# Retention's first turns prepared beside the experts, places and positions moved in the opening's step

## The edit

In the opening, `positions` of a group runs one step later, before attention, and `place` stands behind the weighted values; each scatter runs one step later. The weight splits inside the experts begin at page 2, not 12. The repeats of layer 1 become eight products of 256 columns inside the expert pages 5, 9, ..., 33, copied by ScalarE. Each engine's expert loop calls `between(engine, k)`, which runs parts of retention's start: constants at step 20, memsets at 20 to 24, the combining and normalizing of tiles 0 and 1 at steps 34 to 46, squares of tile 0 at 44, its transposes and high halves at 47. Gathers of a tile wait only for the pages its rows can lie in. The gate and the sum of the first tiles move from VectorE to GpSimd, and tile 0's six products are reordered. Some buffers move to a shared `room`.

```diff
-    SPLIT_AT = [12 + 2 * n for n in range(len(W_PARTS))]
+    SPLIT_AT = [2 + 2 * n for n in range(len(W_PARTS))]
+    LATE_AT = [5 + 4 * n for n in range(4 * B)]
...
-        def scattered_at(t): return LAST[group(t)] + PLACE + t - GROUPS[group(t)][0]
+        def scattered_at(t): return LAST[group(t)] + PLACE + 1 + t - GROUPS[group(t)][0]
...
# vector, opening
-            if k - PLACE in LAST:
-                place(LAST.index(k - PLACE))
             if 0 <= k - 4 < J:
                 modulated(k - 4)
...
             if 0 <= k - 2 < J:
                 weighted_value(k - 2)
+            if k - PLACE in LAST:
+                place(LAST.index(k - PLACE))
             if k - CHOOSE in LAST:
                 choose(LAST.index(k - CHOOSE))
...
# vector, experts
             if k - 1 in SPLIT_AT:
                 split_low(SPLIT_AT.index(k - 1))
+            between(v, k)
...
# scalar, experts
             nc.scalar.copy(flat(m["e_f"][i % 2][:]), EX(i)[:, 0:D]).then_inc(e_f.sem, 1)
+            if i in LATE_AT:
+                nc.scalar.copy(late_row(LATE_AT.index(i))[2], EX(i)[:, D:2 * D]).then_inc(late_kept, 1)
...
-        keep_wide(range(2 * B, 4 * B))
...
# tensor, opening
             if 0 <= k - 1 < J:
                 mix(k - 1)
+            if k - PLACE in LAST:
+                positions(LAST.index(k - PLACE))
...
-            if k - CHOOSE in LAST:
-                positions(LAST.index(k - CHOOSE))
...
# tensor, experts
+            if i - 2 in LATE_AT:
+                pe.wait_ge(late_kept, LATE_AT.index(i - 2) + 1)
             for c in range(KC):
                 last = nc.tensor.transpose(EX(i)[:, c * P:(c + 1) * P], m["xin"][i % AHEAD][:, c * P:(c + 1) * P], keep["ident"][:])
+            if i in LATE_AT:
+                n = LATE_AT.index(i)
+                if n == 0:
+                    pe.wait_ge(rows_ready, 2)
+                which, b, _ = late_row(n)
+                last = nc.tensor.matmul(EX(i)[:, D:2 * D], m["pick"][0:B, b, :], m["rows"][1][0:B, which, :], start=True, stop=True)
...
-        repeat_shifts(1)
-        repeat_gates(1)
+    def pages_by(t): return (2 * B * P * (LAST[group(t)] + 1) - E) // P + E
...
# retention
+    CONSTANTS_AT, ZERO_AT, SQUARES_AT = 20, 20, 44
+    EARLY = ((34, 0, 0), (35, 1, 0), (37, 0, 1), (38, 1, 1), (39, 2, 0), (40, 3, 0), (42, 4, 0), (45, 2, 1), (46, 3, 1))
...
# retention, gpsimd
-        for s, stored in enumerate(passed.stored):
-            pool.wait_ge(stored, 16 * len(range(s, NT, len(passed.stored))))
+        all_stored(pool, passed.pages_by(0))
         gather(0)
+        gather(1)
+        add_joined(0)
+        all_stored(pool, passed.pages_by(2))
+        gather(2, [0, 1])
+        layer_norm(0)
+        add_joined(1)
+        gather(2, [2, 3])
+        rms_norm(0)
+        layer_norm(1)
...
# retention, vector
+            for at, part, t in EARLY:
+                if k == at:
+                    (weigh_first, weigh_second, moments_of_x, scaled, modulated)[part](t)
+            return
         for s in slots:
-            for x in (m["S"][s], m["state"][s]):
-                nc.vector.memset(x[:], 0.0).then_inc(zeroed, 1)
-        combine_sequence(0)
-        moments_of_sequence(0)
-        combine_sequence(1)
-        v.wait_ge(passed.wide_copied, 3 * B)
-        scaled_sequence(0)
-        modulated(0, [0])
-        moments_of_sequence(1)
-        features_low(0, 0)
-        scaled_sequence(1)
-        modulated(0, [1])
-        features_low(0, 1)
-        combine_first(1)
-        moments_of_x(1)
-        scaled(1)
+            features_low(0, s)
...
# retention, scalar
-            front(0, [s])
-            features_high(0, s)
+        if k is not None:
+            if k == SQUARES_AT:
+                front(0)
+            if k == NT:
+                for s in slots:
+                    features_high(0, s)
+            return
+        weigh(2)
...
# retention, tensor
-        pe.wait_ge(passed.wide_copied, 4 * B)
-        features(0, 0)
-        pe.wait_ge(f_lo.sem, f_lo.now(0, 0))
-        inward(0, 0, 0)
-        features(0, 1)
-        for which in (2, 1):
-            inward(0, 0, which)
-        pe.wait_ge(f_lo.sem, f_lo.now(0, 1))
-        for which in (0, 2, 1):
-            inward(0, 1, which)
+        if k is not None:
+            if k == NT:
+                for s in slots:
+                    features(0, s)
+            return
+        for s in slots:
+            pe.wait_ge(f_lo.sem, f_lo.now(0, s))
+            inward(0, s, 0)
+        for s, which in ((0, 2), (1, 2), (0, 1), (1, 1)):
+            if s:
+                pe.wait_ge(passed.results.sem, passed.results.now(NT - 2 if which == 2 else NT - 1))
+            inward(0, s, which)
```

More of the change, by code:

```diff
@@ L147, in pair_slots @@
             self[name] = [[self.tile(f"{name}{s}_{x}", shape, F32R) for x in ("hi", "lo")] for s in range(n)]
-Handover = namedtuple("Handover", "results last_result wide_copied stored")
+Handover = namedtuple("Handover", "results products late_kept stored scattered pages_by")
 def flat(ap):
@@ L236, in build @@
         keep.pair("w_mlp_down", [HC, D])
+        keep.add("room", [4 * KC * 2 * B * P])
         keep.add("r2", [B, J, D])
@@ L242, in _ @@
                 def _(sp):
-                    first[0](sp)
+                    first[0](sp, second[0])
                     second[0](sp)
@@ L252, in _ @@
                 def _(v):
-                    first[2](v)
+                    first[2](v, second[2])
                     second[2](v)
@@ L257, in _ @@
                 def _(act):
-                    first[3](act)
+                    first[3](act, second[3])
                     second[3](act)
@@ L262, in _ @@
                 def _(pe):
-                    first[4](pe)
+                    first[4](pe, second[4])
                     second[4](pe)
@@ L409, in opening, with late_row @@
     wide_to = [flat(keep["gate_row0"][:, b]) for b in range(B)] + [flat(keep["mlp_shift_scale"][:, b]) for b in range(B)]
-    wide_to += [flat(keep["shift_scale"][:, b]) for b in range(B)] + [flat(keep["gate_row1"][:, b]) for b in range(B)]
+    def late_row(n):
+        half, b = n % 2, n // 2 % B
+        if n < 2 * B:
+            return SHIFTS[1] + half, b, keep["shift_scale"][:, b, half, :]
+        return GATES[1][half], b, keep["gate_row1"][:, b, half, :]
     def EX(i): return bank[i % 2]
@@ L417, in opening, with sync @@
     n_loaded = 2 * KC * (J // 2) + len(down_parts)
-    def sync(sp):
+    def sync(sp, between):
         sp.dma_start(m["c_col"][:], a["c"]).then_inc(c_in, 16)
@@ L455, in sync @@
             sp.dma_start(m["xin"][i % AHEAD][:], slot_in[i * P:(i + 1) * P, :]).then_inc(x_in[i % AHEAD], 16)
+            between(sp, i)
             if i - AHEAD - 4 >= 0:
@@ L508, in gpsimd, with vector @@
             scatter(t)
-    def vector(v):
+    def vector(v, between):
         step = Steps(v, Signal(v_steps, 0))
@@ L776, in vector, with scalar @@
                 split_low(SPLIT_AT.index(k - 1))
-    def scalar(act):
+            between(v, k)
+    def scalar(act, between):
         def copy_rows(l):
@@ L901, in scalar, with tensor @@
                 split_high(SPLIT_AT.index(k))
-        keep_wide(range(2 * B, 4 * B))
-    def tensor(pe):
+            between(act, k)
+    def tensor(pe, between):
         def mod_columns(l):
@@ L920, in mod_rows, with repeat_gates, repeat_shifts @@
                 last.then_inc(rows_done, 1)
-        def repeat_gates(l):
-            pe.wait_ge(rows_ready, l + 1)
+        def repeat_gates():
+            pe.wait_ge(rows_ready, 1)
             pe.wait_ge(picked, 1)
             for b in range(B):
-                for n, which in enumerate(GATES[l]):
-                    last = nc.tensor.matmul(wide_bank(5 * l + b + l)[:, n * D:(n + 1) * D], m["pick"][0:B, b, :], m["rows"][l][0:B, which, :],
+                for n, which in enumerate(GATES[0]):
+                    last = nc.tensor.matmul(wide_bank(b)[:, n * D:(n + 1) * D], m["pick"][0:B, b, :], m["rows"][0][0:B, which, :],
                                             start=True, stop=True)
                 last.then_inc(wide_done, 1)
-        def repeat_shifts(l):
-            pe.wait_ge(rows_ready, l + 1)
+        def repeat_shifts():
+            pe.wait_ge(rows_ready, 1)
             pe.wait_ge(picked, 1)
             for b in range(B):
-                if l == 0:
-                    pe.wait_ge(wide_copied, b + 1)
-                nc.tensor.matmul(wide_bank(2 * l + B + b)[:], m["pick"][0:B, b, :], flat(m["rows"][l][0:B, SHIFTS[l]:SHIFTS[l] + 2, :]),
+                pe.wait_ge(wide_copied, b + 1)
+                nc.tensor.matmul(wide_bank(B + b)[:], m["pick"][0:B, b, :], flat(m["rows"][0][0:B, SHIFTS[0]:SHIFTS[0] + 2, :]),
                                  start=True, stop=True).then_inc(wide_done, 1)
@@ L1110, in tensor @@
                 expert_down(k - 3, experts[k - 3])
-        repeat_shifts(1)
-        repeat_gates(1)
```

(129 more changed lines are left out.)

26 lines of the change are left out of this document (12 added, 14 removed).

## The program it belongs to

```python
mod = (silu(L0_c) @ L0_wmod).reshape(B, 6, 1, -1)       # sa, ca, ga, sb, cb, gb
h = layernorm(x) * (1 + ca) + sa
x = x + ga * decaying_recurrence(h)                      # layer 0, token mixing
h = layernorm(x) * (1 + cb) + sb
x = x + gb * experts_top2_of_16(h)                       # layer 0, experts
mod = (silu(L1_c) @ L1_wmod).reshape(B, 6, 1, -1)
h = layernorm(x) * (1 + ca) + sa
# layer 1: retention and its own MLP
r = rmsnorm(h); q, k, v, g = r @ q_w, r @ k_w, r @ v_w, r @ g_w
o = rmsnorm(chunk_retention(rope(q) * DK ** -0.5, rope(k), v)) * silu(g)
r2 = o @ o_w + h
r2 = r2 + gated_mlp(rmsnorm(r2))
x = x + ga * r2
h = layernorm(x) * (1 + cb) + sb
x = x + gb * quantized_gated_mlp(h)
```

## Where the time went without the edit

| | before |
|---|---|
| timed runs, median (lowest to highest) | 660.35 us (659.71 to 663.25) |
| profiled execution: time, span | 662.06 us, 660.3 us |
| mean granted TensorE clock | 0.906 |
| busy: PE, VectorE, ScalarE, GpSimd | 567.3, 394.5, 261.7, 275.3 us |
| DMA moved, mean rate | 51.39 MB, 78 GB/s |
| row scatters / row gathers on GpSimd | x32 / x32, 31.5 / 33.6 us |

### One profiled run, no edit

The page is one execution under the profiler, slowest core; times in us unless marked ns, Lnnn a source line. Parts: engine busy times, 40 slices in busy tenths (PEclk is TensorE's granted clock), DMA queues, the critical chain, the costliest instruction groups (busy, mean ns, idle before and its releaser), DMA issues. The chain is left out here.

```text
span 660.3 us, 10093 instructions
## 1 busy us (share of the span) xinstructions
PE 567.3 (86%) x3362; PEld 480.6 (73%) x3362; DVE 394.5 (60%) x1124; ACT 261.7 (40%) x602; POOL 275.3 (42%) x330
## 2 busy tenths in 40 slices
PE   2887785477999846999999999956999999999996
PEld 2476674346899634888888888845888888888885
DVE  4725777753344447788778878532564676764632
ACT  1353322013677513455454535422445424323331
POOL 2211244660000156688898675221343443443432
PEclk9987887556999957999999999976999999999998
DMA  8969400224666323032112202002101110000010
GB/s 260 233 201 313 148 33 32 79 95 128 184 186 187 121 84 99 22 80 81 34 48 72 45 12 55 1 0 40 17 17 26 21 24 1 1 32 1 33 33 32
DMA packets 81234, 51.39 MB, mean 78 GB/s; under 512 B 52384, under 2 KB 77216, under 8 KB 81056
## 3 DMA queue, kind: packets, MB, share of 16 engines
q1 hardware_dynamic: 76496, 41.59, 23.0%
q0 software_dynamic: 3072, 8.39, 3.9%
q10 hardware_dynamic: 1616, 0.78, 0.5%
HBM read 32.12 MB, written 18.61 MB: 77 GB/s over the span
## 5 line engine op out<-in xcount | busy, mean ns | idle before, releaser
L1296 POOL TENSOR_TENSOR mlp_h_lo<-mlp_hid,mlp_h_hi 128x512 fp32r<-128x512 f32 (+1 forms) x48 | 63.9, 1331 | 129.1 <-ACT mlp_h_hi L1463 129.1
L1605 POOL DMA_INDIRECT ret_y<-slot_out,slot x32 | 33.6, 1050 | 86.0 <-DMA slot_out<-front_yout 78.0
L1463 ACT CAST mlp_h_hi<-mlp_hid 128x512 fp32r<-128x512 f32 (+1 forms) x48 | 29.8, 620 | 45.6 <-DVE mlp_hid L1369 25.3
L1371 DVE SCALAR_TENSOR_TENSOR mlp_hid<-bank,mlp_s_in,mlp_sil 128x512 f32<-128x512 f32 (+1 forms) x24 | 18.0, 752 | 42.4 <-ACT mlp_sil L1455 42.4
L1081 PE MATMUL bank<-w_exp,front_e_f 128*128 x188 | 40.7, 341 | 0.1
L1369 DVE TENSOR_TENSOR mlp_hid<-mlp_sil,bank 128x512 f32<-128x512 f32 (+1 forms) x24 | 16.5, 687 | 40.3 <-ACT mlp_sil L1455 40.3
L109 PE MATMUL bank<-w_qkvg_hi,ret_f_hi 128*128 128x512 f32 x96 | 39.4, 410 | 0.9 <-DVE ret_f_lo L1746 0.9
L109 PE MATMUL bank<-mlp_f_hi,w_mlp_hi 128*128 128x512 f32 x88 | 36.3, 413 | 2.8 <-DVE mlp_f_lo L1345 2.8
L109 PE MATMUL bank<-w_qkvg_lo,ret_f_hi 128*128 128x512 f32 x96 | 38.2, 398 | 0.0
L109 PE MATMUL bank<-w_qkvg_hi,ret_f_lo 128*128 128x512 f32 x96 | 38.2, 398 | 0.0
L761 DVE TENSOR_TENSOR front_e_hid<-front_e_silu,bank 128x96 f32<-128x96 f32 x47 | 11.9, 254 | 43.0 <-ACT front_e_silu L879 43.0
(11 more groups left out here) (284 smaller groups left out, 1707.2 us busy)
## 6 DMA issues: line engine op xcount, KB each, us to landing
slot_in<-front_zeros SPq DMA_DIRECT2D x1, 6016.0 KB, 20.8
front_xin<-slot_in SPq DMA_DIRECT2D x47, 128.0 KB, 2.2
slot_out<-front_yout SPq DMA_DIRECT2D x47, 128.0 KB, 1.9
ret_rope<-in_rope SPq DMA_DIRECT2D x8, 512.0 KB
x<-in_x SPq DMA_DIRECT2D x8, 256.0 KB, 8.1
out<-x SPq DMA_DIRECT2D x8, 256.0 KB, 2.3
w_exp<-in_w_gate SPq DMA_DIRECT2D x8, 192.0 KB, 4.0
w_exp<-in_w_up SPq DMA_DIRECT2D x8, 192.0 KB, 4.0
```

Source lines behind the costliest of these rows:

```text
L1296: nc.gpsimd.tensor_tensor(m["h"][1][part, j, :], m["hid"][g % 2][part, :], f32(m["h"][0][part, j, :]), ALU.subtract).then_inc(h_lo.sem, 1)
L1371: nc.vector.scalar_tensor_tensor(hid, up, m["s_in"][part, 1, j:j + 1], sil, ALU.mult, ALU.mult).then_inc(prod.sem, 1)
L1463: nc.scalar.copy(m["h"][0][hidden(j), j, :], m["hid"][g % 2][hidden(j), :]).then_inc(h_hi.sem, 1)
L1605: nc.gpsimd.indirect_dma_start(y_of(t)[:, k, b, :], None, slot_out, bass.IndirectOffsetOnAxis(ap=keep["slot"][:, k, t, b:b + 1], axis=0)). ...
```

## On the chip

The kernel now needs 3.6% less time.

The changed kernel took 637.13 us (median of 4 runs, 636.16 to 638.05) beside 660.03 us (median of 4 runs) for the kernel before on the same chip: a ratio of 0.9642 with a 95% interval of 0.9608 to 0.9677, faster by 22.9 us. The profiled execution spans 636.0 us where the one before spans 660.3 us, 24.3 us less. TensorE's busy time hardly moved, 562.0 us after and 567.3 us before; what went is idle time.

A forecast was written before the change was run, and what follows sets the result against it. The prediction took the opening and the handover from experts to retention, with TensorE carrying the path, as the bound. From 660.35 us it took 16 net for the handover and 4 for the opening: 640.4, predicted 641 us, range 634 to 650.

The forecast's parts named there:

- The main cause: Opening and handover set the end; gathering, weighing, normalizing and turning first tiles beside the experts was to end the handover's waits.
- The handover up to the turned rotation: Experts to retention: the rotation is turned at about 235.0 us in place of 257.26, 22.3 us earlier.
- The 36 products: Retention's first products: 8.3 us at full-clock spacing of 0.23 us, starting about 1 us after the last expert product.
- The rotation hides behind the four products that now follow both q/k ones: Retention's start: the new product order covers the rotation, before which TensorE had waited 5.28 us.
- The repeats inside the experts: Expert pages: the second layer's repeats, formerly 225.18 to 228.89 us, move in and cost 3.7 us.
- VectorE's pieces between expert pages: Experts: about thirteen pieces of 0.5 to 1.3 us stand between expert products; 2.5 us of stalls allowed.
- The opening: Before the expert pages: later positions and places ready next-step work during the places; estimated gain 4 us.
- VectorE's two waits that were to vanish: Opening: VectorE's waits of 3.9 us (scan) and 3.0 us (mixed moments) mostly vanish.
- The limit named with it: Opening: GpSimd still has 32 scatters at 1.27 us, and the last group's choice follows the previous group's places.
- The route to a slower kernel: Experts: VectorE's pieces cost 0.5 us on 47 pages (23 us), later scatters 4 us; near 669 us; slower 0.03.

## Review

### Why the prediction was right

The time lay in the range: 641 us was forecast (634 to 650) and 637.13 us measured. The main cause is the one named. Before, the first retention product started 16.0 us after the last expert product (240.92 and 224.9 us), while the results were stored, gathered, combined and normalized and TensorE had only the repeats and the first transposes to run; then it waited again for tile 0's rotation until 257.26 us. The change runs this chain beside the experts, and the rotation is turned 8.4 us after the last expert product in place of 32.4 us. With this chain alone put behind the experts again, and all else as changed, the kernel took 670.58 us, and waits of 17.3 and 10.3 us stood in front of the transposes and of the rotation. That is more than the 660.95 us of the kernel before, because the chain as put back is slower than the old one; so the run shows where the gain comes from, and the traces how large it is.

Term by term:

- *The handover up to the turned rotation, 22.3 us forecast.* It gave 24.0 us (32.4 to 8.4). The 36 products took 8.4 us at full clock, as forecast (8.3 us). The forecast had the first of them 1 us behind the last expert product; it follows at once, because tile 0 is transposed and halved while the last pages run.
- *"The rotation hides behind the four products that now follow both q/k ones".* This step was wrong in its reason. With the six products in their old order the kernel took 635.19 us, and the turn still came 0.22 us after the start of the last product. The wait of 5.28 us came from VectorE and GpSimd: by the trace before, tile 0's last product started at 251.60 us, but VectorE waited 3.90 us for tile 1's gathers, combined and normalized tile 1 from 249.04 us on and took tile 0's rotation only at 254.33 us. They now do that work beside the experts.
- *The first turn, not in the sum at all.* From the turned rotation to the first products with the values it took 10.5 us before and 6.4 us after, 4.1 us that were missed. It looks like the clock, which was at half there; but with needless products added to the kernel before, which kept it at 1.00 from 256 to 264 us, TensorE came to its next transposes 7.0 us after the turn in place of 7.2 us (4.2 us in the changed kernel). VectorE, freed of tile 2's combining, takes the masks 2.4 us after the turn in place of 6.4 us. The clock has a share behind that: TensorE waited only 2.2 us in this stretch before, so with its work as slow as it was no more than that could have gone. The 4.1 us need free helpers and the full clock together; how they divide is not shown.
- *The repeats inside the experts, 3.7 us forecast.* Mis-sized: they cost 6.5 us, 0.82 us on each of 8 pages (1.41 us for a page without, 2.24 us with one). The forecast took the length of the products at the handover, where they ran in one row, about 0.5 us each; between other work each also brings pauses of TensorE in front and behind, 0.33 us of them ahead of the next products.
- *VectorE's pieces between expert pages, 2.5 us allowed.* Mis-sized the other way: the pages beside them were 0.6 us longer in sum. Another 0.7 us lies behind the last page, with tile 0's transposes and a wait of 0.48 us. The experts as a whole became 8.1 us longer where 6.2 us were forecast.
- *The opening, 4 us forecast.* From a mark ahead of the first changed step to the first page it is 4.1 us (88.05 to 84.02 us). VectorE's two waits that were to vanish did: 3.9 us for the scan to nothing, 3.0 us for the mixed moments to 0.3 us. With the opening alone put back the kernel took 639.72 us, a ratio to the kernel before of 0.9691 in place of 0.9642, which is 3.2 us. The limit named with it, GpSimd's scatters, is now reached: 24 of them, 1.29 us apart, run in one row up to the experts' start.

The sum of the forecast was a gain of 20 us; the profiled executions differ by 24.3 us and the medians by 22.9 us. The difference is mainly the first turn. That the other terms add up so well is in part luck: the handover gave 1.7 us more than forecast, and the experts took 1.9 us more. The route to a slower kernel, a break of the experts' pipeline by VectorE's pieces, did not occur: 0.6 us in place of the 23 us it would have needed.

### What to carry to other kernels

Where two stages meet, follow the first work of the next stage past the first wait: here TensorE, which waited at the seam, waited a second time 16 us later and ran late a third time, because VectorE and GpSimd, its helpers, were still at the work that the seam had held up. Price a product moved into a tight pipeline by the length of a period with and without it, not by its own length: 0.82 us here for about 0.5 us of product. When one execution is compared with another, take a mark ahead of the first changed line; one profiled execution here was 3 us early before any change acted.

### What the runs showed of the hardware

TensorE's clock did not follow its busy time at once. In the run of the kernel before with 33 needless products, these ran back to back from 227.8 us; the granted clock was still 0.50 from 228 to 232 us, with TensorE busy 4.00 of 4.00 us, then 0.76, and 1.00 from 236 us. From 236 to 240 us TensorE was busy 2.87 of 4 us, and between 240 and 246 us the clock was at 0.72 on average, though TensorE was then busy 5.11 of 6 us.

In the opening the clock also differs between executions, ahead of any line that the changes touch. From 30 to 54 us it averaged 0.81 in the kernel before and 0.93 in the changed kernel with the opening put back, and VectorE reached the same step at 65.84 and at 62.80 us. All eight profiled executions keep that order: 0.80 or 0.81 with 65.57 to 66.27 us, 0.86 with 64.18 to 64.72 us, 0.93 with 62.80 us.
